# Projecting the cos and sin rows of a block by two accumulated products, in place of one product of their sum, in a hand-ordered kernel on eight cores

## The chip, the cores and the metric

One Trainium2 chip with eight NeuronCores. Each core runs the same program on one sequence of the batch of eight and writes its own part of the output; the cores exchange nothing. The metric is the device time in microseconds of the slowest core.

## The reference

```
xn  = layernorm(x)                              # x: 8 x 512 x 128, one 512 x 128 sequence per core
k   = exp(1j * 10 * (xn @ Wk));  v = xn @ Wv     # 1024 channels (16 heads of 64)
rot = exp(1j * t * freqs)
out_pos   = real(cumsum(v * rot, time) * conj(rot)) / sqrt(t + 1)
out_assoc = real(cumsum(v * conj(k shifted by one step), time) * k) / sqrt(t + 1)
s = (out_pos * gate_pos + out_assoc * gate_assoc) @ Wo
ternary_linear(x, w) = (x / (rms(x) + 1e-8)) @ ternary(w).T
g = silu(ternary_linear(gelu(ternary_linear(xn, w_up)), w_down))
result = x + s * g
```

The real part of a product of two phasors is a sum of a cos term and a sin term. It is this sum, for `out_assoc`, that the change is about.

## The kernel before

The 1024 channels are eight blocks `c` of 128, channels on the partitions and the 512 time steps in the free dimension. Even and odd steps are kept apart (`EVEN`, `ODD`, 256 columns each). Every engine has its instructions written out by hand in one fixed order, and semaphores are the only other ordering. One loop over `c` on each engine holds, in that order, the pieces of the two attention parts and of the feed-forward part.

The associative part of a block: TensorE makes `keys(c)` and `values(c)` (three products each, of split float32 halves); ScalarE converts the keys to whole turns (`whole`), VectorE takes the fraction, and ScalarE makes cos and sin in `trig` (`key_trig`). VectorE multiplies values and shifted phasors (`bind_even`, `bind_odd`), scans (`scan_assoc`) and adds (`sum_odd`). GpSimd multiplies by the phasors (`probe_assoc`, one instruction of 128x1024) and adds the sin rows to the cos rows (`sum_probed`, line 270). TensorE projects the 128x512 sum with `wo` onto `ps_out`, four products, in `project_summed(c)`, which runs one block later. For the last block GpSimd does nothing: VectorE multiplies by the phasors and TensorE projects cos and sin rows by two products each (`project_assoc` with `terms` of 2).

The position part of a block `p` ("position p") runs in loop step `c` as `POSITION_AT` has it: positions 0, 1, 2 in steps 0, 1, 2; 3 and 4 in step 3; 5 in step 4; 6 and 7 in step 5. TensorE makes `value_sums(p)`, ScalarE scales half of it (`outer_scaled(p)`, here also outer(p)), VectorE makes weights, binds and scans (`chunk_weights`, `bind_pos`, `scan_pos`), GpSimd turns back and sums (`turn_back`, `y_sum`, giving `y`), and TensorE's `project_parts(p)` multiplies with `w_part`, which ScalarE's `part_weights(p)` has made by four scalings of `wo`. After all eight, ScalarE copies `ps_parts`, and `spread` adds it to `ps_out`.

The feed-forward part is spread over the same steps: ternary weights (`sign` on ScalarE, `ternary` on VectorE), `up(r)` for four row groups `r`, Gelu in `hidden(r)` with the scale `q` (the reciprocal root mean square of the input rows, which GpSimd makes at the start), transposes `h_back(r)` on TensorE, their copies `copy_h(r)` on ScalarE, and `down()`. ScalarE's `squares(r)` sum the squares of h; their mean (semaphore `s_hms`) gets its root on GpSimd (`s_hroot`), and the reciprocal scales the final silu. `project_lags` adds a product of neighbouring time tiles to `ps_out`. At the end come `spread`, the products of the last block and of block 6, and on VectorE gate, residual and the store.

The order of TensorE's last stages before, by loop step: step 4 has values(5), keys(7), project_summed(3), project_parts(3) and (4), value_sums(6), h_back(0) to (3); step 5 has values(6), project_summed(4), project_parts(5), value_sums(7), project_lags, down; step 6 has values(7), project_summed(5), project_parts(6) and (7).

Of the kernel before, what the change touches and what calls it, by code (L numbers as in the profile page):

```python
# [88 lines left out]
def build(nc, x, params, w_k, w_v, w_v_t, w_o, w_up_t, w_down_t, out):  # L89
    ctx = ExitStack()  # L90
    with ctx:
# [3 lines left out]
        def sem(name):  # L95
            return ctx.enter_context(nc.semaphore(name))
# [80 lines left out]
        s_v, s_pd, s_outer, s_w = (sem(n) for n in ("v_done", "sums_done", "outer_scaled", "w_done"))  # L177
        s_bind, s_pscan, s_turned, s_y, s_parts = (sem(n) for n in ("pos_bound", "pos_scan", "pos_turned", "y_done", "parts_projected"))
        s_aeven, s_aodd, s_ascan, s_asum = (sem(n) for n in ("assoc_even_bound", "assoc_odd_bound", "assoc_scan", "assoc_odd_sum"))
        s_aprobe, s_asummed, s_passoc, s_last = (sem(n) for n in ("assoc_probed", "assoc_summed", "assoc_projected", "last_probed"))  # L180
        s_copied, s_out, s_res, s_fin, s_store = (sem(n) for n in ("parts_copied", "out_done", "gated", "final_done", "store_done"))

        def parity(tiles, e):
# [50 lines left out]
        def _(pool):  # L234
            def k_low(n):
                pool.wait_ge(s_wkhi, n + 1)
                nc.gpsimd.tensor_tensor(piece(wk[1], n), piece(wk_in, n), piece(wk[0], n).bitcast(F32), ALU.subtract).then_inc(s_wklo, 1)
# [25 lines left out]
                rows = assoc[:, c % NP, :, :, :].rearrange("p j e l -> p j (e l)")  # L263
                nc.gpsimd.tensor_tensor(rows, rows, trig[:, c % NT, :, :], ALU.mult).then_inc(s_aprobe, 1)  # L264

            def sum_probed(c):

                pool.wait_ge(s_aprobe, c + 1)
                rows = assoc[:, c % NP, :, :, :].rearrange("p j e l -> p j (e l)")
                nc.gpsimd.tensor_tensor(rows[:, COS, :], rows[:, COS, :], rows[:, SIN, :], ALU.add).then_inc(s_asummed, 1)  # L270

            def input_rms():

                nc.gpsimd.tensor_tensor(sd, var, half, ALU.pow).then_inc(s_q, 1)
                pool.wait_ge(s_rstd, 1)
                pool.wait_ge(s_q, 1)
                nc.gpsimd.tensor_tensor(rms, sd, rstd, ALU.mult).then_inc(s_q, 1)
                pool.wait_ge(s_q, 2)
                nc.gpsimd.tensor_tensor(rms, rms, rms_eps, ALU.add).then_inc(s_q, 1)
                k_low(0)  # L280
                pool.wait_ge(s_q, 3)
                nc.gpsimd.tensor_tensor(q, rms, neg_one, ALU.pow).then_inc(s_q, 1)

            nc.gpsimd.memset(ones[:, :], 1.0).then_inc(s_ones, 1)
            nc.gpsimd.iota(t_row[:, :], [[R, NL]], base=0, channel_multiplier=0, allow_small_or_imprecise_dtypes=True).then_inc(s_trow, 1)
# [12 lines left out]
            pool.wait_ge(s_veps, 1)  # L298
            nc.gpsimd.tensor_tensor(rstd, var_eps, neg_half, ALU.pow).then_inc(s_rstd, 1)
            input_rms()  # L300
            k_low(1)
            v_low(0)
            v_low(1)
# [3 lines left out]
            lag_weights(1)  # L307
            for c in range(CB - 1):
                probe_assoc(c)
                sum_probed(c)  # L310
                for p in POSITION_AT[c]:
                    turn_back(p)
                    y_sum(p)
                if c == 0:
                    k_low(2)
                if c == 1:
                    v_low(2)
                if c == 5:
                    pool.wait_ge(s_hms, 1)
                    nc.gpsimd.tensor_tensor(h_rms[:, 1, :], h_rms[:, 0, :], half, ALU.pow).then_inc(s_hroot, 1)  # L320

        @block.vector
        def _(dve):
# [186 lines left out]
        def _(act):  # L510
# [62 lines left out]
                nc.scalar.activation(ps_ff[n], (wu_in, wd_in)[n][:, :], ACT.Sign).then_inc(s_sign, 1)  # L573

            def hidden(r):
                act.wait_ge(s_up, r + 1)
                nc.scalar.activation(h[:, r, :], ps_ff[r % 2], ACT.Gelu, scale=q[:, r:r + 1]).then_inc(s_gelu, 1)

# [39 lines left out]
            for c in range(CB):  # L618
                if c + 2 < CB:
                    key_trig(c + 2)  # L620
                if c + 3 < CB:
                    whole(c + 3)
                if c == 0:
                    v_high(1)
                for p in POSITION_AT[c][1:]:
                    if c != 3:
                        outer_scaled(p)
                if c == 1:
                    rotor_abs(1)
                    rotor_trig(1)  # L630
                    lag_high()
                    magnitudes(0)
                    magnitudes(1)
                if c == 2:
                    part_weights(3)
                    part_weights(4)
                    rotor_abs(2)
                    rotor_trig(2)
                    sign(0)
                    sign(1)  # L640
                if c == 3:
                    hidden(0)
                    hidden(1)
                    outer_scaled(POSITION_AT[3][1])
                    hidden(2)
                    outer_scaled(POSITION_AT[4][0])
                    hidden(3)
                    nc.scalar.activation(warm[:, :], warm[:, :], ACT.Silu)
                if c == 4:
                    for r in range(R):  # L650
                        copy_h(r)
                    squares(0)
                if c == 5:
                    for r in range(1, R):
                        squares(r)
                    act.wait_ge(s_hss, R)
                    nc.scalar.mul(h_rms[:, 0, :], h_sum[:, :], 1.0 / FF).then_inc(s_hms, 1)
                if c + 1 < CB and c != 3 and POSITION_AT[c + 1]:
                    outer_scaled(POSITION_AT[c + 1][0])
                if c + 1 in (1, 2, 5, 6, 7):  # L660
                    part_weights(c + 1)
                if c == 6:
                    act.wait_ge(s_hroot, 1)
                    nc.scalar.activation(h_rms[:, 2, :], h_rms[:, 1, :], ACT.Identity, bias=RMS_EPS).then_inc(s_heps, 1)
                    act.wait_ge(s_parts, CB)
                    nc.scalar.copy(parts[:, :, :].rearrange("p n m -> p (n m)"), ps_parts).then_inc(s_copied, 1)
# [3 lines left out]
        def _(pe):  # L670
# [34 lines left out]
                                            start=(c == 0 and side == 0), stop=(c == CB - 1), skip_group_check=True)  # L705
                last.then_inc(s_parts, 1)

            def project_assoc(c, e, rows, terms):

                for a in range(2):  # L710
                    for j in range(terms):
                        last_product = nc.tensor.matmul(ps_out[:, 2 * a + e, :], rows[:, j, :].rearrange("p (l a) -> p a l", a=2)[:, a, :], wo[:, c, :],  # L712
                                                        start=(c == 0 and e == EVEN and a == 0), stop=(c == CB - 1 and j == SIN), skip_group_check=True)
                return last_product

            def project_summed(c):
                pe.wait_ge(s_asummed, c + 1)
                for e in (EVEN, ODD):
                    last_product = project_assoc(c, e, assoc[:, c % NP, :, e, :], 1)
                last_product.then_inc(s_passoc, 1)  # L720

            def lag_products(n):
# [21 lines left out]
                last.then_inc(s_up, 1)  # L744

            def h_back(r):
                if r < 2:
                    pe.wait_ge(s_gelu, r + 3)
                else:
                    pe.wait_ge(s_hT, r - 1)  # L750
                for f in range(FB):
                    last = nc.tensor.transpose(ps_ff[r % 2][:, f * P:(f + 1) * P], h[:, r, f * P:(f + 1) * P], ident)
                last.then_inc(s_hback, 1)
# [38 lines left out]
            for c in range(CB):  # L792
                if c + 1 < CB:
                    values(c + 1)
                if c + 3 < CB:
                    keys(c + 3)
                if c == 0:
                    lag_products(0)
                if c == 1:
                    pe.wait_ge(s_rr, 3)  # L800
                if 0 < c < CB - 1:
                    project_summed(c - 1)
                if c == 2:
                    pe.wait_ge(s_wabs, 2)
                    nc.tensor.matmul(ps_ff[1][:, 0:2], ones[:, :], wabs[:, :], start=True, stop=True).then_inc(s_wsum, 1)
                if c == 3:
                    up(0)
                    up(1)
                if c:
                    for p in POSITION_AT[c - 1]:  # L810
                        project_parts(p)
                for p in POSITION_AT[c][1:]:
                    value_sums(p)
                if c == 3:
                    up(2)
                if c + 1 < CB and POSITION_AT[c + 1]:
                    value_sums(POSITION_AT[c + 1][0])
                if c == 0:
                    lag_products(1).then_inc(s_lag, 1)
                if c == 3:  # L820
                    up(3)
                if c == 4:
                    for r in range(R):
                        h_back(r)
                if c == 5:
                    project_lags()
                    down()
            pe.wait_ge(s_copied, 1)
            for r in range(R):
                spread(r)  # L830
            pe.wait_ge(s_last, 1)
            project_assoc(CB - 1, EVEN, last, 2)
            project_summed(CB - 2)
            pe.wait_ge(s_last, 2)
            project_assoc(CB - 1, ODD, assoc[:, (CB - 1) % NP, :, ODD, :], 2).then_inc(s_out, 1)


def pack_params(freqs, gate):
# [23 lines left out]
```

## Time and profile before

| what | us |
|---|---|
| median of 3 timed runs | 80.87 (80.05 to 80.87) |
| profiled execution | 80.65 |
| span of its slowest core (7) | 78.9 |
| spans of the eight cores | 77.3 to 78.9 |
| busy in core 7: TensorE / VectorE / GpSimd / ScalarE | 62.6 / 61.9 / 60.7 / 54.7 |

The span runs from the first to the last instruction of a core; the device time has some 1.75 us more around it. Times of instructions are us from the start of the core's span. PE is TensorE, PEld its loads of stationary operands, DVE VectorE, ACT ScalarE, POOL GpSimd. A float32 product of TensorE leaves two records, so four products of `project_summed` are "x8"; a float32 transpose leaves one.

### The profile page before, as it was taken

To read this page: it belongs to the slowest core of one execution; us is meant where nothing else is said; L and a number is where in the kernel's file an instruction comes from. 1 tells how busy PE (TensorE), PEld (TensorE's weight loads), DVE (VectorE), ACT (ScalarE), POOL (GpSimd) and SP (SyncE) were. 2 spreads that over 40 slices of the span, in tenths; PEclk is the share of its full clock that TensorE was granted. 3 is DMA by queue.
4 is the path that set the end of the run, shared out by engine and by line. 5 is a ranking of instruction groups with operands and counts; after the bars stand their busy time and mean duration, and the time that the engine had idled before them with its cause. 6 is when DMAs were issued, how large, how long until landed. Compare 5 with 4: busy or idle time off the path is not lost.

```text
span 78.9 us, 1127 instructions; the slowest of 8 cores (77.3 to 78.9 us)
## 1 busy us (share of the span) xinstructions
PE 62.6 (79%) x303; PEld 47.1 (60%) x303; DVE 61.9 (78%) x139; ACT 54.7 (69%) x136; POOL 60.7 (77%) x69
## 2 busy tenths in 40 slices
PE   3999795599996867945999359998929999969800
PEld 1335572375653746914985227986918999769700
DVE  2199677999999989896889999899366799992160
ACT  3306787299998599999999579605897996094000
POOL 6738986995999999999709988999895869990000
PEclk9999999999999999999579995699999999999998
DMA  1368999400000000000000000000000000000004
GB/s 15 127 158 249 249 245 298 127 3 0 0 4 0 0 4 8 0 0 0 0 0 0 0 0 4 0 0 0 0 0 8 0 4 0 0 0 0 0 10 123
DMA packets 4166, 3.23 MB, mean 41 GB/s; under 512 B 320, under 2 KB 3392, under 8 KB 4160
## 3 DMA queue, kind: packets, MB, share of 16 engines
q1 hardware_dynamic: 4016, 3.15, 14.3%
q8 instruction: 2, 0.03, 0.2%
q14 instruction: 4, 0.03, 0.2%
q10 hardware_dynamic: 144, 0.02, 0.2%
HBM read 2.90 MB, written 0.26 MB: 40 GB/s over the span
## 4 chain that ended last, share of the span: by engine, by line
PE 39%; ACT 21%; DVE 20%; POOL 9%; issue 7%; DVEq 0%; ACTq 0%
PE psum L682 8%; PE psum L673 8%; PE psum L712 7%; ACT w_part L561 6%; PE psum L704 6%; PE psum L759 5%; POOL assoc L264 3%; DVE assoc L374 3%; PE psum L766 3%; DVE turn_r L327 2%; ACT turn_n L538 2%; DVE psum L367 2%; DVE assoc L378 2%; POOL assoc L270 2%; ACT trig L548 2%
## 5 line engine op out<-in xcount | busy, mean ns | idle before, releaser
L264 POOL TENSOR_TENSOR assoc<-assoc,trig 128x1024 f32<-128x1024 f32 x7 | 16.6, 2375 | 3.3 <-DVE assoc L378 3.3
L252 POOL TENSOR_TENSOR turned<-pos_s,rot 128x512 f32<-128x512 f32 x8 | 10.2, 1280 | 2.3 <-DVE pos_s L353 1.8
L712 PEld LDWEIGHTS psum<-wo,assoc 128*128 128x128 f32 x64 | 10.1, 227 | 0.7
L374 DVE TENSOR_TENSOR_SCAN assoc<-psum,assoc 128x255 f32<-128x255 f32 x16 | 10.1, 672 | 0.0
L561 ACT ACTIVATE w_part<-wo,coef 128x128 f32<-128x128 f32 x32 | 10.0, 400 | 0.0
L712 PE MATMUL psum<-wo,assoc 128*128 128x128 f32 x64 | 10.0, 310 | 0.0
L270 POOL TENSOR_TENSOR assoc<-assoc 128x512 f32<-128x512 f32 x7 | 9.3, 1333 | 0.6
L704 PE MATMUL psum<-w_part,y 128*128 128x256 f32 x32 | 8.0, 384 | 1.4 <-ACT w_part L561 1.4
L337 DVE SCALAR_TENSOR_TENSOR psum<-psum,rot,outer 128x128 f32<-128x128 f32 x16 | 4.9, 355 | 4.1 <-ACT outer L554 3.0
L682 PE MATMUL psum<-xnT_hi,wv_hi 128*128 128x512 f32 x8 | 4.2, 523 | 3.9 <-DVE psum L367 3.9
L673 PE MATMUL psum<-warm_pe 128*128 128x512 bf16 x16 | 6.2, 574 | 1.2 <-DVE warm_pe L427 1.2
L704 PEld LDWEIGHTS psum<-w_part,y 128*128 128x128 f32 x32 | 5.7, 190 | 2.2 <-issue 1.6
L538 ACT ACTIVATE turn_n<-psum 128x512 int32<-128x512 f32 x8 | 4.7, 590 | 3.2 <-PE psum L682 3.2
L367 DVE SCALAR_TENSOR_TENSOR psum<-psum,par,trig 128x512 f32<-128x512 f32 x8 | 6.0, 754 | 0.5
L359 DVE SCALAR_TENSOR_TENSOR assoc<-psum,par,trig 128x510 f32<-128x510 f32 x8 | 5.9, 741 | 0.5 <-ACT trig L548 0.5
L327 DVE SCALAR_TENSOR_TENSOR turn_r<-psum,turn_n 128x512 f32<-128x512 f32 x8 | 5.5, 682 | 1.1 <-ACT turn_n L538 1.1
L245 POOL TENSOR_TENSOR w_lag<-wo,coef 128x1536 f32<-128x1536 f32 x2 | 5.5, 2764 | 1.0 <-DVE coef L400 1.0
L554 ACT ACTIVATE outer<-psum,rot 128x128 f32<-128x128 f32 x16 | 5.0, 367 | 1.8 <-PE psum L682 1.8
L682 PE MATMUL psum<-xpd_hi,wv_hi 128*128 128x512 f32 x8 | 4.5, 562 | 1.6 <-DVE psum L337 1.2
L378 DVE TENSOR_TENSOR assoc<-psum,assoc 128x512 f32<-128x512 f32 x8 | 5.5, 690 | 0.2
L726 PE MATMUL psum<-w_lag,wvt 128*128 128x384 f32 x16 | 5.5, 485 | 0.0
L682 PE MATMUL psum<-xnT_hi,wk_hi 128*128 128x512 f32 x8 | 3.8, 480 | 1.9 <-DVE turn_r L327 1.4
(129 smaller groups left out, 165.4 us busy)
## 6 DMA issues: line engine op xcount, KB each, us to landing
wk_in<-w_k_dram SPq DMA_DIRECT2D x2, 256.0 KB, 5.9
wv_in<-w_v_dram SPq DMA_DIRECT2D x2, 256.0 KB, 4.9
wo<-w_o_dram SPq DMA_DIRECT2D x1, 512.0 KB, 6.8
wvt<-w_v_t_dram SPq DMA_DIRECT2D x1, 512.0 KB, 8.4
xt<-x_dram SPq DMA_DIRECT2D x1, 256.0 KB, 2.8
wu_in<-w_up_t_dram SPq DMA_DIRECT2D x1, 256.0 KB, 6.5
wd_in<-w_down_t_dram SPq DMA_DIRECT2D x1, 256.0 KB, 6.8
out_dram<-res SPq DMA_DIRECT2D x2, 128.0 KB, 2.2
```

Of the source, the lines that this page charges most:

```text
L252: nc.gpsimd.tensor_tensor(turned[:, :, :, :], pos_s[:, c % 2, :, :].unsqueeze(2).broadcast_to((P, 2, 2, NL)), chunk_rotors(c).unsqueeze(1) ...
L264: nc.gpsimd.tensor_tensor(rows, rows, trig[:, c % NT, :, :], ALU.mult).then_inc(s_aprobe, 1)
L270: nc.gpsimd.tensor_tensor(rows[:, COS, :], rows[:, COS, :], rows[:, SIN, :], ALU.add).then_inc(s_asummed, 1)
L327: nc.vector.scalar_tensor_tensor(turn_r[:, c % 2, :], ps_k, TURNS, turn_n[:, c % 2, :], ALU.mult, ALU.subtract).then_inc(s_r, 1)
L367: nc.vector.scalar_tensor_tensor(ps_assoc, ps_v[:, L:T].unsqueeze(1).broadcast_to((P, 2, L)), gate_assoc[:, c:c + 1], trig[:, c % NT, :, 0 ...
L374: nc.vector.tensor_tensor_scan(row, ps_assoc[:, j, 0:L - 1], row, 0.0, ALU.add, ALU.add).then_inc(s_ascan, 1)
L378: nc.vector.tensor_tensor(assoc[:, c % NP, :, ODD, :], ps_assoc, assoc[:, c % NP, :, EVEN, :], ALU.add).then_inc(s_asum, 1)
L561: nc.scalar.mul(w_part[:, c, n, :], wo[:, c, :], coef[:, c, n:n + 1]).then_inc(s_wpart, 1)
L673: nc.tensor.matmul(ps_k, warm_pe[:, 0:P], warm_pe[:, :], start=True, stop=True)
L682: last = nc.tensor.matmul(out, w[w_part][:, c * P:(c + 1) * P], data[x_part][:, :], start=(n == 0), stop=(n == 2))
L704: last = nc.tensor.matmul(ps_parts[:, side * 2 * DM:(side + 1) * 2 * DM], y[:, c % NY, side, :], w_part[:, c, 2 * side:2 * side + 2, :].re ...
L712: last_product = nc.tensor.matmul(ps_out[:, 2 * a + e, :], rows[:, j, :].rearrange("p (l a) -> p a l", a=2)[:, a, :], wo[:, c, :], start=( ...
```

## The change

`sum_probed` and its semaphore go. `project_summed(c)` waits for `probe_assoc` and has eight products instead of four, cos rows and sin rows accumulated in PSUM. Beside it these steps stand elsewhere:

- GpSimd: the reciprocal root `q` goes from the start to the end of step 2, and ScalarE waits for it before the first Gelu; the root of h's mean square goes from the end of step 5 to directly behind probe_assoc(5), ahead of turn_back(6).
- TensorE: project_lags goes from step 5 to the end of step 2; h_back(0) to the end of step 3, h_back(1) ahead of project_parts in step 4, h_back(2) and (3) behind them; down to the end of step 4.
- ScalarE: part_weights(4) behind hidden(2), part_weights(5) behind the copies in step 4, (6) and (7) in step 5; copy_h(0) into step 3; squares(0) and (1) at the end of step 4, (2) and (3) stay in step 5, behind outer(7).

```
-            def sum_probed(c):
-                pool.wait_ge(s_aprobe, c + 1)
-                rows = assoc[:, c % NP, :, :, :].rearrange("p j e l -> p j (e l)")
-                nc.gpsimd.tensor_tensor(rows[:, COS, :], rows[:, COS, :], rows[:, SIN, :], ALU.add).then_inc(s_asummed, 1)
...
             def input_rms():
...
-                k_low(0)
-                pool.wait_ge(s_q, 3)
-                nc.gpsimd.tensor_tensor(q, rms, neg_one, ALU.pow).then_inc(s_q, 1)
...
             input_rms()
+            k_low(0)
...
             for c in range(CB - 1):
                 probe_assoc(c)
-                sum_probed(c)
+                if c == 5:
+                    pool.wait_ge(s_hms, 1)
+                    nc.gpsimd.tensor_tensor(h_rms[:, 1, :], h_rms[:, 0, :], half, ALU.pow).then_inc(s_hroot, 1)
                 for p in POSITION_AT[c]:
                     turn_back(p)
                     y_sum(p)
...
-                if c == 5:
-                    pool.wait_ge(s_hms, 1)
-                    nc.gpsimd.tensor_tensor(h_rms[:, 1, :], h_rms[:, 0, :], half, ALU.pow).then_inc(s_hroot, 1)
+                if c == 2:
+                    pool.wait_ge(s_q, 3)
+                    nc.gpsimd.tensor_tensor(q, rms, neg_one, ALU.pow).then_inc(s_q, 1)
...
             def hidden(r):
+                if r == 0:
+                    act.wait_ge(s_q, 4)
...
                 if c == 2:
                     part_weights(3)
-                    part_weights(4)
...
                     hidden(2)
+                    part_weights(4)
                     outer_scaled(POSITION_AT[4][0])
                     hidden(3)
+                    copy_h(0)
                     nc.scalar.activation(warm[:, :], warm[:, :], ACT.Silu)
                 if c == 4:
-                    for r in range(R):
+                    for r in range(1, R):
                         copy_h(r)
-                    squares(0)
+                    part_weights(5)
                 if c == 5:
-                    for r in range(1, R):
+                    for r in range(2, R):
                         squares(r)
                     act.wait_ge(s_hss, R)
                     nc.scalar.mul(h_rms[:, 0, :], h_sum[:, :], 1.0 / FF).then_inc(s_hms, 1)
+                    part_weights(6)
                 if c + 1 < CB and c != 3 and POSITION_AT[c + 1]:
                     outer_scaled(POSITION_AT[c + 1][0])
-                if c + 1 in (1, 2, 5, 6, 7):
+                if c < 2:
                     part_weights(c + 1)
+                if c == 4:
+                    squares(0)
+                    squares(1)
+                if c == 5:
+                    part_weights(7)
...
-            def project_assoc(c, e, rows, terms):
+            def project_assoc(c, e, rows):
                 for a in range(2):
-                    for j in range(terms):
+                    for j in (COS, SIN):
...
             def project_summed(c):
-                pe.wait_ge(s_asummed, c + 1)
+                pe.wait_ge(s_aprobe, c + 1)
                 for e in (EVEN, ODD):
-                    last_product = project_assoc(c, e, assoc[:, c % NP, :, e, :], 1)
+                    last_product = project_assoc(c, e, assoc[:, c % NP, :, e, :])
...
             def h_back(r):
-                if r < 2:
-                    pe.wait_ge(s_gelu, r + 3)
-                else:
-                    pe.wait_ge(s_hT, r - 1)
+                pe.wait_ge(s_gelu, min(r + 3, R))
+                need(pe, s_hT, r - 1)
...
+                if c == 4:
+                    h_back(1)
                 if c:
                     for p in POSITION_AT[c - 1]:
                         project_parts(p)
+                if c == 4:
+                    h_back(2)
+                    h_back(3)
...
+                if c == 2:
+                    project_lags()
                 if c == 3:
                     up(3)
+                    h_back(0)
                 if c == 4:
-                    for r in range(R):
-                        h_back(r)
-                if c == 5:
-                    project_lags()
                     down()
```

## Rows read from the trace of the kernel before

**Rows 1.** Spans and mean granted clocks of the cores.
```profile
core 3: 78.2 us, clock 0.965
...
core 5: 77.3 us, clock 0.995
...
core 7: 78.9 us, clock 0.952
```

**Rows 2.** One stretch of core 7: length, busy of PE, PEld, DVE, ACT, POOL; PEclk.
```profile
47.00:50.00 3.00, 2.83 (x8) 2.29 (x9) 2.76 (x6) 2.97 (x6) 2.42 (x5) 0.57 0.01 3
```

**Rows 3.** Timeline of core 7, TensorE: start, us, instruction, [idle before <- releaser].
```profile
47.17 0.58 PE L682 MATMUL psum<-xnT_hi,wv_hi 128*128 128x512 f32 x1 [0.90 <-DVE psum L367]
```

**Rows 4.** The page of core 7, busy times.
```profile
PE 62.6 (79%) x303; PEld 47.1 (60%) x303; DVE 61.9 (78%) x139; ACT 54.7 (69%) x136; POOL 60.7 (77%) x69
```

**Rows 5.** Timeline of core 7, 21 to 38 us: GpSimd, TensorE, VectorE, ScalarE, VectorE.
```profile
21.23 1.27 POOL L270 TENSOR_TENSOR assoc<-assoc 128x512 f32<-128x512 f32 x1
...
25.99 0.50 PE L682 MATMUL psum<-xnT_hi,wk_lo 128*128 128x512 f32 x1 [1.05 <-POOL wk_lo L237]
...
28.76 0.56 DVE L382 TENSOR_TENSOR lag_lo<-psum,lag_hi 128x384 fp32r<-128x384 f32 x1 [0.24 <-ACT lag_hi L565]
...
33.56 2.45 ACT L561 ACTIVATE w_part<-wo,coef 128x128 f32<-128x128 f32 x8
...
37.84 0.75 DVE L392 SCALAR_TENSOR_TENSOR wu<-h,wthr,psum 128x512 fp32r<-128x512 f32 x1 [0.99 <-ACT psum L573]
```

**Rows 6.** Timeline of core 5 (full clock), TensorE, 47 to 64 us.
```profile
47.08 0.50 PE L682 MATMUL psum<-xnT_hi,wv_hi 128*128 128x512 f32 x1 [0.89 <-DVE psum L367]
...
48.56 1.09 PE L712 MATMUL psum<-wo,assoc 128*128 128x128 f32 x8
49.49 1.89 PE L704 MATMUL psum<-w_part,y 128*128 128x256 f32 x8
...
51.91 1.03 PE L752 MATMUL psum<-signed,h 128*128 128x128 f32 x8
...
57.39 1.10 PE L704 MATMUL psum<-w_part,y 128*128 128x256 f32 x4 [1.43 <-ACT w_part L561]
...
60.26 3.74 PE L759 MATMUL psum<-wd,hT 128*128 128x128 f32 x32
63.76 0.48 PE L682 MATMUL psum<-xnT_hi,wv_hi 128*128 128x512 f32 x1
```

**Rows 7.** Timeline of core 7, the tail: ScalarE's copy and VectorE's first final product.
```profile
69.06 0.59 ACT L666 COPY parts<-psum 128x512 f32<-128x512 f32 x1 [1.88 <-PE psum L704]
...
74.69 0.42 DVE L505 TENSOR_TENSOR res<-psum,gt 128x256 f32<-128x256 f32 x1 [3.09 <-PE psum L712]
```

**Rows 8.** Timeline of core 7, idle time of TensorE and of GpSimd ahead of block 4.
```profile
36.32 0.50 PE L682 MATMUL psum<-xnT_hi,wv_hi 128*128 128x512 f32 x1 [1.91 <-DVE psum L367]
...
41.23 2.38 POOL L264 TENSOR_TENSOR assoc<-assoc,trig 128x1024 f32<-128x1024 f32 x1 [2.27 <-DVE assoc L378]
```

**Rows 9.** Timeline of core 5, ScalarE: outer(7), squares(2), the mean of the squares.
```profile
59.22 0.63 ACT L554 ACTIVATE outer<-psum,rot 128x128 f32<-128x128 f32 x2 [0.41 <-PE psum L682]
...
60.55 0.63 ACT L582 ACTIVATE h_sq<-h 128x512 f32<-128x512 f32 x1
...
62.12 0.21 ACT L657 ACTIVATE h_rms<-h_sum 128x4 f32<-128x4 f32 x1
```

**Rows 10.** Timeline of core 7, GpSimd: position 3, the block after position 4, the root.
```profile
44.91 1.29 POOL L252 TENSOR_TENSOR turned<-pos_s,rot 128x512 f32<-128x512 f32 x1
...
49.84 2.36 POOL L264 TENSOR_TENSOR assoc<-assoc,trig 128x1024 f32<-128x1024 f32 x1
...
65.91 1.03 POOL L320 TENSOR_TENSOR h_rms<-h_rms,small 128x4 f32<-128x4 f32 x1
```

**Rows 11.** Timeline of core 5, VectorE: bind_odd(6).
```profile
62.11 0.76 DVE L367 SCALAR_TENSOR_TENSOR psum<-psum,par,trig 128x512 f32<-128x512 f32 x1
```

More of the change, by code:

```diff
@@ L179, in build @@
         s_aeven, s_aodd, s_ascan, s_asum = (sem(n) for n in ("assoc_even_bound", "assoc_odd_bound", "assoc_scan", "assoc_odd_sum"))
-        s_aprobe, s_asummed, s_passoc, s_last = (sem(n) for n in ("assoc_probed", "assoc_summed", "assoc_projected", "last_probed"))
+        s_aprobe, s_passoc, s_last = (sem(n) for n in ("assoc_probed", "assoc_projected", "last_probed"))
         s_copied, s_out, s_res, s_fin, s_store = (sem(n) for n in ("parts_copied", "out_done", "gated", "final_done", "store_done"))
@@ L706, in project_parts @@
                 last.then_inc(s_parts, 1)
-            def project_assoc(c, e, rows, terms):
+            def project_assoc(c, e, rows):
                 for a in range(2):
-                    for j in range(terms):
+                    for j in (COS, SIN):
                         last_product = nc.tensor.matmul(ps_out[:, 2 * a + e, :], rows[:, j, :].rearrange("p (l a) -> p a l", a=2)[:, a, :], wo[:, c, :],
-                                                        start=(c == 0 and e == EVEN and a == 0), stop=(c == CB - 1 and j == SIN), skip_group_check=True)
+                                                        start=(c == 0 and e == EVEN and a == 0 and j == COS), stop=(c == CB - 1 and j == SIN), skip_group_check=True)
                 return last_product
             def project_summed(c):
-                pe.wait_ge(s_asummed, c + 1)
+                pe.wait_ge(s_aprobe, c + 1)
                 for e in (EVEN, ODD):
-                    last_product = project_assoc(c, e, assoc[:, c % NP, :, e, :], 1)
+                    last_product = project_assoc(c, e, assoc[:, c % NP, :, e, :])
                 last_product.then_inc(s_passoc, 1)
@@ L831, in _ @@
             pe.wait_ge(s_last, 1)
-            project_assoc(CB - 1, EVEN, last, 2)
+            project_assoc(CB - 1, EVEN, last)
             project_summed(CB - 2)
             pe.wait_ge(s_last, 2)
-            project_assoc(CB - 1, ODD, assoc[:, (CB - 1) % NP, :, ODD, :], 2).then_inc(s_out, 1)
+            project_assoc(CB - 1, ODD, assoc[:, (CB - 1) % NP, :, ODD, :]).then_inc(s_out, 1)
 def pack_params(freqs, gate):
```

## Prediction

> **What bounds the kernel now.** I read the spans and clocks of the cores first, because the time is that of the slowest core. Core 7 needs 78.9 us, core 5 runs the same instructions in 77.3 and core 3 in 78.2 [rows 1]. Core 7's excess is the clock: between 47 and 50 us its granted clock averages 0.57, between the levels of 1.2 and 2.4 GHz [rows 2], after TensorE had waited 0.90 us for VectorE [rows 3]. Core 5 ran that stage at full clock, so I take TensorE's durations from core 5. So 80.65 us (span 78.9 and 1.75 around it) holds some 1.6 us that come from a slow stretch of the clock. The median of the three timed runs is 0.22 above the profiled 80.65, less than the late start of a core below, within which I leave it.
>
> Next the busy times: TensorE 62.6, VectorE 61.9, GpSimd 60.7, ScalarE 54.7 us [rows 4]. No engine bounds the whole, so I read the timeline of each engine by stage. From 15 to 46 us VectorE is the chain: its few gaps there end on ScalarE, 0.24 us before the low part of the lags and 0.99 us before the ternary weights [rows 5]. From 47 us on TensorE is nearly without a gap: core 5's queue shows one wait of 1.43 us, on ScalarE's part weights, between the values of block 5 and the down product [rows 6]. GpSimd ends none of the last waits: the copy of the parts waits for TensorE, and so does the final product on VectorE [rows 7].
>
> **What the front gains.** Taking the sum of block 0 (1.27 us) out of GpSimd's queue brings its low part of the K weights forward, for which TensorE's third keys product waits 1.05 us. ScalarE's next conversion follows that product, and the 0.24 us wait of VectorE for ScalarE's `lag_high` goes. Eight scalings of `w_part` take 2.45 us [rows 5]; moving the four of position 4 behind takes half, some 1.2 us, out of the queue ahead of `sign`, more than the 0.99 us that VectorE waits there. VectorE has no other wait before block 4, so it reaches `bind_odd(4)` 0.24 + 0.99 = 1.23 us earlier, and values(5), which waits for it, starts at 47.17 - 1.23 = 45.94 on core 7's scale. Bounds: 0.99 if only the second wait goes, about 1.3 with the releases around them.
>
> **What costs nothing there.** `project_lags` goes to block 2, in front of TensorE's 1.91 us of idle time ahead of values(4) [rows 8]; so do the doubled products of blocks 0 to 2 (0.93 us more each, below). If that idle time were gone, they would delay values(4) by the excess over 1.91. The reciprocal root `q` goes behind GpSimd's position 2, ahead of 2.27 us of idle time [rows 8]; its own wait is long over, and turn_back(3) behind it needs a scan that comes after that. ScalarE's new wait on `q` holds Gelu and all behind it, but `q` is some 1 us of work in a gap that ends before 40 us, and Gelu's input comes no earlier; without the gap it would cost at most that 1 us. `h_back(0)` waits for the third Gelu, with values(5) queued behind it, and ScalarE's copy of it holds the load of the Silu table and key_trig(6); values(5) waits for VectorE anyway, in a gap like that of 0.90 us [rows 3], and the trig tiles are first read a block later.
>
> **What the middle pays.** Here the queue order decides. I add up what TensorE has in its queue from values(5) to value_sums(7), the last product that position 7 needs, at core 5's spacing [rows 6]. Values(5) and keys(7) take 48.56 - 47.08 = 1.48. Four products of a block, eight records, took 49.49 - 48.56 = 0.93; project_summed(3) and (4) now have eight products, 1.86 each, 3.72 together. (The added product has the shape of the one it joins, so I take its spacing. The ends are nothing more at all, if its load hid fully behind its neighbour, and 1.86 more per block at half clock.) h_back(1), (2) and (3) take 1.5, since two tiles took 1.03. Project_parts(3), (4) and value_sums(6) take 51.91 - 49.49 = 2.42. Down takes 63.76 - 60.26 = 3.50; before, it stood behind value_sums(7), and now it stands ahead of values(6). Values(6) takes half of 1.48, 0.74. Project_parts(5), value_sums(7) and the release of ScalarE take 59.22 - 57.39 = 1.83 [rows 6, 9].
>
> The sum is 15.2 us; before, core 5 took 59.22 - 47.08 = 12.1 for the same stretch, with its waits. The wait of 1.43 us is gone from it, because part_weights(5) now ends some 5 us ahead of project_parts(5), and I find no other wait in the row: the copies of `hT`, which down needs, run during value_sums(6). Down is early, and nobody needs it before the silu at the end; but it holds up values(6), so `bind_even(6)` on VectorE, and value_sums(7), so ScalarE's outer(7). That starts at 45.94 + 15.2 = 61.1, against 59.22 in core 5: the front's gain is spent and 1.9 us more.
>
> **What the end pays.** ScalarE now has squares(2) and (3) behind outer(7), and GpSimd has the root of their mean, with its wait, ahead of turn_back(6). Before it stood behind y(7). ScalarE went from outer(7) to the mean in 62.12 - 59.22 = 2.90 us with three squares; a square is (62.12 - 60.55) / 2 = 0.8, so 2.1 now, and 0.2 for the mean: 63.4 [rows 9]. GpSimd, idle since probe(5), waits until then with the finished scan of position 6 behind it, takes 1.03 for the root, and then has two positions at 49.84 - 44.91 = 4.93, the time that positions 3 and 4 took [rows 10]. So y(7) is done at 63.4 + 0.1 + 1.0 + 5.0 = 69.5. TensorE finishes project_parts(7) 1.10 later (the length of four such records, [rows 6]), at 70.6; before, the copy of the parts started at 69.06. This is +1.55. Behind the copy comes the old tail of 74.69 - 69.06 = 5.63 us [rows 7], and in it project_summed(6) with its second product, +0.93: at that point TensorE runs without waiting, since `last` is ready. GpSimd's removed sum of block 6 is not what the tail waited for.
>
> The sum for core 7: +1.55 + 0.93 = +2.5, so 80.65 + 2.5 = 83.15. The slow stretch of the clock has no part in this, and so the slowest core is then the one that starts late: core 3's span is 0.9 over that of core 5 [rows 1], partly for that reason. All eight cores follow the same chain, so a late core ends late: up to 84.05. I forecast 83.7, nearer the late end, as the slowest of eight counts. TensorE's idle time between value_sums(7) and values(7), over 3 us, may lower the clock behind it, but project_parts(7) waits for y(7) anyway.
>
> **The Trainium skill against the row.** The rows show TensorE nearly gapless after 47 us while GpSimd is waiting or ahead. "Perfetto Trace Analysis", section "Identifying the Most-Contended Engine", judges TensorE by the busy share of its weight loads and the other engines by their occupancy. Here this is 60% for TensorE against 78% and 77% for VectorE and GpSimd, so by that rule work that goes from GpSimd to TensorE relieves a contended engine; its result is the third rival.
>
> **Rivals.**
> First, the clock: some core falls to the lower level in the stretch behind 46 us. Before, the idle time of 0.90 us there preceded it. Now TensorE waits there too, a little less, while from block 4 on every record counts. Price: what core 7 lost against core 5, 78.9 - 77.3 = 1.6, so 84.75 to 85.65. For it: one core of eight is enough. Against: fewer gaps.
> Second, the root's wait is covered, because the squares come sooner than I add up. Then VectorE's bind_odd(6) sets the end: 61.1 + (62.11 - 59.22) = 64.0 [rows 9, 11], 0.8 to its end, values(7) 0.74, project_summed(5) 1.86, and two part products 1.9: 69.3, so +0.25, and +0.93 in the tail: 81.8, to 82.7 with a late core.
> Third, relief (faster): GpSimd's freed 9 us let every position come out early, and TensorE's added products fit into its gaps. The front's 1.23 then reach the end, the tail pays 0.93, and no core loses the 1.6: from core 3's 78.2, 78.2 - 1.23 + 0.93 + 1.75 = 79.65. It decides if TensorE gets from values(5) to value_sums(7) in the old 12.1 us instead of 15.2; the single wait of 1.43 that it could fill is too short for 1.86 + 3.5.
>
> **How the numbers follow.** My forecast has 0.55 (83.0 to 84.3), the clock 0.2, the covered wait 0.12, relief 0.05, and 0.08 is for sums that fall short so that the effects cancel. The forecast, the clock and the covered wait are slower by over 1%: 0.87. About 1% (80.06 to 81.68) is what a measurement of this kernel tells from no change: 0.08 within it, 0.05 faster. The range takes in the covered wait below and the clock above: 81.7 to 85.7.
>
> **What the new profile would show.** Right: no wait before the ternary products; values(5) near 45.9; TensorE without a gap until value_sums(7) near 61, with down ahead of values(6); GpSimd idle for 6 us behind probe(5), ended by ScalarE's mean; TensorE idle some 3 us before values(7) and again before project_parts(7); the last VectorE products near 77. Wrong: project_summed in less than 1.8 us at full clock; the root starting before 62; a last chain through VectorE's scans instead of ScalarE's squares and GpSimd's positions.

## The result, and the profile after

| | kernel before | changed kernel |
|---|---|---|
| median of the runs | 80.87 us (80.05 to 81.06, 4 runs) | 85.32 us (85.01 to 85.58, 4 runs) |
| ratio | | 1.0592 [1.0536, 1.0649] |
| profiled execution | 80.65 us, span 78.9 | 85.31 us, span 83.6 |

The change costs 4.45 us. The forecast, 83.7 with a range of 81.7 to 85.7, had the direction, and the range holds the time; the likeliest value is 1.6 us short. Here and below a median is over all executions, while a ratio and its interval leave out those in which the cores of a die ran longer at a lower clock than the rest, or the time was over 1.5% above the fastest. These are the spans of the cores [rows 1], three of the eight.

```profile
core 0: 81.9 us, clock 0.967
...
core 5: 82.0 us, clock 0.967
...
core 7: 83.6 us, clock 0.948
```

Busy times on core 7 [rows 4]: GpSimd lost 8.7 us, as intended, TensorE gained 6.2.

```profile
PE 68.8 (82%) x359; PEld 53.7 (64%) x359; DVE 63.3 (76%) x139; ACT 54.6 (65%) x136; POOL 52.0 (62%) x62
```

The timeline of core 7, TensorE, from block 2 to values(7) [rows 3, 6, 8]:

```profile
37.53 2.04 PE L715 MATMUL psum<-wo,assoc 128*128 128x128 f32 x16
...
46.28 0.50 PE L685 MATMUL psum<-xnT_hi,wv_hi 128*128 128x512 f32 x1 [0.45 <-DVE psum L361]
...
47.77 2.04 PE L715 MATMUL psum<-wo,assoc 128*128 128x128 f32 x16
49.65 0.60 PE L753 MATMUL psum<-signed,h 128*128 128x128 f32 x4
...
53.58 3.84 PE L760 MATMUL psum<-wd,hT 128*128 128x128 f32 x32
57.17 0.47 PE L685 MATMUL psum<-xnT_hi,wv_hi 128*128 128x512 f32 x1
...
61.15 0.39 PE L685 MATMUL psum<-xpd_hi,wv_lo 128*128 128x512 f32 x1
65.28 0.80 PE L685 MATMUL psum<-xnT_hi,wv_hi 128*128 128x512 f32 x1 [3.74 <-DVE psum L361]
...
66.73 3.62 PE L715 MATMUL psum<-wo,assoc 128*128 128x128 f32 x16
70.14 2.57 PE L707 MATMUL psum<-w_part,y 128*128 128x256 f32 x8
```

Sixteen records of a doubled project_summed take 49.65 - 47.77 = 1.88 us. Down (53.58) stands ahead of values(6) (57.17), and from 46.28 to 61.5 the queue has no gap. Then comes the idle time of 3.74 us. Behind it everything is long: the same sixteen records take 70.14 - 66.73 = 3.41 us. The windows of core 7 say why (length, busy of PE, PEld, DVE, ACT, POOL, then PEclk):

```profile
58.00:61.00 3.00, 3.00 (x23) 2.85 (x22) 2.15 (x5) 0.19 (x1) 0.00 (x0) 1.00 0.00 0
...
67.00:70.00 3.00, 3.00 (x16) 3.00 (x16) 2.97 (x7) 0.00 (x0) 2.78 (x5) 0.50 0.00 0
70.00:73.00 3.00, 2.71 (x10) 1.96 (x9) 2.96 (x2) 0.26 (x1) 1.82 (x1) 0.75 0.00 0
```

TensorE ran at 2.4 GHz ahead of the idle time, at 1.2 GHz behind it. All eight cores show a granted clock of 0.50 to 0.65 between 67 and 70 us; in the kernel before, a stretch at the low level cost core 7 its 1.6 us against core 5 [rows 1, 2].

The same core from 61 us on, ScalarE, GpSimd and VectorE, in order of time [rows 7, 9 to 11]:

```profile
61.58 0.63 ACT L548 ACTIVATE outer<-psum,rot 128x128 f32<-128x128 f32 x2 [3.38 <-PE psum L685]
...
63.94 1.02 POOL L304 TENSOR_TENSOR h_rms<-h_rms,small 128x4 f32<-128x4 f32 x1 [6.50 <-ACT h_rms L654]
...
69.06 0.46 POOL L259 TENSOR_TENSOR y<-turned 128x128 f32<-128x128 f32 x1
69.47 2.34 POOL L264 TENSOR_TENSOR assoc<-assoc,trig 128x1024 f32<-128x1024 f32 x1
...
69.91 2.46 DVE L473 TENSOR_TENSOR last<-assoc,trig 128x512 f32<-128x512 f32 x1
...
72.74 0.59 ACT L669 COPY parts<-psum 128x512 f32<-128x512 f32 x1 [6.45 <-PE psum L707]
...
79.31 0.42 DVE L499 TENSOR_TENSOR res<-psum,gt 128x256 f32<-128x256 f32 x1 [5.62 <-PE psum L715]
```

Position 7 is ready at 69.06 + 0.46 = 69.5, as forecast, but the copy of the parts starts at 72.74, not 70.6: project_parts(6) and (7) begin at 70.14 and run until 72.7. They no longer wait for `y`; TensorE itself is late.

### The profile page after: what moved, and what is told of

It is laid out like the page before. It is cut to its first block, busy times and chain, and to the rows that moved or that the text cites. A ratio compares the mean times of both kernels' runs of the same rounds, so it can differ in the third digit from the quotient of the medians.

```text
span 83.6 us, 1235 instructions; the slowest of 8 cores (81.9 to 83.6 us)
## 1 busy us (share of the span) xinstructions
PE 68.8 (82%) x359; PEld 53.7 (64%) x359; DVE 63.3 (76%) x139; ACT 54.6 (65%) x136; POOL 52.0 (62%) x62
## 2 busy tenths in 40 slices
DMA packets 4167, 3.25 MB, mean 39 GB/s; under 512 B 320, under 2 KB 3392, under 8 KB 4160
## 4 chain that ended last, share of the span: by engine, by line
PE 56%; DVE 27%; issue 7%; ACT 6%; DVEq 1%; ACTq 0%
PE psum L715 18%; PE psum L685 12%; PE psum L676 8%; PE psum L707 7%; PE psum L760 5%; DVE psum L361 4%; DVE turn_r L321 3%; DVE assoc L368 3%; DVE assoc L353 3%; PE psum L767 2%; DVE pos_s L347 2%; DVE prod L340 2%; DVE assoc L372 2%; DVE psum L331 2%; PE psum L753 2%
## 5 line engine op out<-in xcount | busy, mean ns | idle before, releaser
L715 PEld LDWEIGHTS psum<-wo,assoc 128*128 128x128 f32 x120 | 16.7, 214 | 0.6
L715 PE MATMUL psum<-wo,assoc 128*128 128x128 f32 x120 | 16.8, 299 | 0.0
L252 POOL TENSOR_TENSOR turned<-pos_s,rot 128x512 f32<-128x512 f32 x8 | 10.2, 1277 | 3.1 <-DVE pos_s L347 3.0
L555 ACT ACTIVATE w_part<-wo,coef 128x128 f32<-128x128 f32 x32 | 10.1, 399 | 0.0
L368 DVE TENSOR_TENSOR_SCAN assoc<-psum,assoc 128x255 f32<-128x255 f32 x16 | 10.1, 671 | 0.0
L707 PE MATMUL psum<-w_part,y 128*128 128x256 f32 x32 | 8.7, 407 | 0.0
L707 PEld LDWEIGHTS psum<-w_part,y 128*128 128x128 f32 x32 | 6.3, 210 | 0.8
L685 PEld LDWEIGHTS psum<-xnT_hi,wv_hi 128*128 128x128 f32 x8 | 1.6, 201 | 6.2 <-DVE psum L361 5.9
L676 PEld LDWEIGHTS psum<-warm_pe 128*128 128x128 bf16 x16 | 2.1, 139 | 4.9 <-issue 3.5
```

The source lines that it names most:

```text
L252: nc.gpsimd.tensor_tensor(turned[:, :, :, :], pos_s[:, c % 2, :, :].unsqueeze(2).broadcast_to((P, 2, 2, NL)), chunk_rotors(c).unsqueeze(1) ...
L368: nc.vector.tensor_tensor_scan(row, ps_assoc[:, j, 0:L - 1], row, 0.0, ALU.add, ALU.add).then_inc(s_ascan, 1)
L555: nc.scalar.mul(w_part[:, c, n, :], wo[:, c, :], coef[:, c, n:n + 1]).then_inc(s_wpart, 1)
L676: nc.tensor.matmul(ps_k, warm_pe[:, 0:P], warm_pe[:, :], start=True, stop=True)
L685: last = nc.tensor.matmul(out, w[w_part][:, c * P:(c + 1) * P], data[x_part][:, :], start=(n == 0), stop=(n == 2))
L707: last = nc.tensor.matmul(ps_parts[:, side * 2 * DM:(side + 1) * 2 * DM], y[:, c % NY, side, :], w_part[:, c, 2 * side:2 * side + 2, :].re ...
```

## The experiments

Each kernel was run beside the kernel before, whose medians there were 80.79 (first and second group) and 80.74 (third). Root late, gap filled, down late and the first run of the products alone are the first group, on one chip; the second and third ran on another. The changed kernel, run again in the second group, gave 86.19 (85.88 to 86.71), ratio 1.0731 [1.0573, 1.0889]; it is the reference for the experiments. Differences of medians between groups are therefore rougher than the stages read below.

> The changed kernel once more, beside the next three on the same chip, since the first experiments ran on another day's chip than it did. If e3's gain came from the clock: its time here is 0.5 or more above 85.09 (the kernel with the filled gap). If the granted clock of 0.81 between 24 and 36 us that three experiments showed belongs to the chip and not to those edits, it shows here too.

Both came out: the time is 1.1 above 85.09, and the clock of 0.81 is there. It is 0.9 above its first median, and outside of the prediction's range. The profiles of all these runs, but for the one of 166.81 us below, show between 24 and 36 us a granted clock of 0.81 to 0.90; those of the kernel before and of the changed one in the first comparison show 1.00. With doubled products the way from bind_odd(3) to bind_odd(4) is longer in these profiles: 10.6 to 11.5 us by core (46.28 - 34.80 = 11.5 on core 7), against 10.2 to 10.3 in the first comparison (45.47 - 35.21 on core 7). What lowered the clock there was not found.

Most of what follows is read from two stages, measured in each core that the profile holds: from the start of bind_odd(4) on VectorE to the start of the copy of the parts on ScalarE, and from there to the first final product on VectorE.

| kernel | median | bind_odd(4) to copy | copy to product |
|---|---|---|---|
| before | 80.87 | 21.1 (cores 1, 2, 3, 5), 21.6 to 22.7 (others) | 5.6 |
| changed (first comparison) | 85.32 | 26.0 to 27.3 | 6.6 |
| root late | 86.15 | 25.8 to 27.0 | 6.6 |
| gap filled | 85.09 | 25.3 | 6.6 |
| gap filled and root late | 84.68 | 24.4 | 6.6 |
| down late | 81.53 | 21.8 | 6.6 |
| down and root late | 80.62 | 20.9 | 6.6 |
| products alone, in the old order | 83.21 | 23.0 | 6.6 |
| order alone, with sums | 81.56 | 23.4 to 24.3 | 5.6 |
| order with sums, down and root late | 77.37 | 19.2 (one core 19.9) | 6.0 (one core 5.6) |

**Root late.** In the changed kernel GpSimd's root of the mean square goes back behind position 7.

```diff
-                if c == 5:
-                    pool.wait_ge(s_hms, 1)
-                    nc.gpsimd.tensor_tensor(h_rms[:, 1, :], h_rms[:, 0, :], half, ALU.pow).then_inc(s_hroot, 1)
                 for p in POSITION_AT[c]:
                     turn_back(p)
                     y_sum(p)
+                if c == 5:
+                    pool.wait_ge(s_hms, 1)
+                    nc.gpsimd.tensor_tensor(h_rms[:, 1, :], h_rms[:, 0, :], half, ALU.pow).then_inc(s_hroot, 1)
```

> The changed kernel with the root of h's mean square back behind y(7) on GpSimd. Theory A (the prediction's): project_parts(7) waits for y(7), which the root's wait holds up; then the parts are copied some 2 us sooner and the time falls from 85.3 to about 83.3. Theory B (the clock): TensorE works at the lower level from values(7) on and reaches project_parts(7) after y(7) in most cores; then y(7) comes near 67 instead of 69.5, TensorE's row stays as it is and the time stays within 0.4 of 85.3.

Measured: 86.15 (85.92 to 86.5), ratio 1.0685 [1.061, 1.0759]; no gain. Both forecasts started from 85.3 and missed the time, theory B's by 0.45 us; its mechanism is what the trace shows. The timeline of core 2 (TensorE, GpSimd, TensorE, ScalarE):

```profile
66.54 0.80 PE L685 MATMUL psum<-xnT_hi,wv_hi 128*128 128x512 f32 x1 [3.74 <-DVE psum L361]
...
67.43 0.46 POOL L259 TENSOR_TENSOR y<-turned 128x128 f32<-128x128 f32 x1
...
67.98 3.62 PE L715 MATMUL psum<-wo,assoc 128*128 128x128 f32 x16
...
71.39 2.12 PE L707 MATMUL psum<-w_part,y 128*128 128x256 f32 x8
73.55 0.58 ACT L669 COPY parts<-psum 128x512 f32<-128x512 f32 x1 [4.44 <-PE psum L707]
```

y(7) is ready at 67.9, 3.5 us before TensorE comes to project_parts. With down early and the low clock, the root's wait ends nothing.

**Gap filled.** Fourteen warm-up products, which write nothing that is used, go into TensorE's idle time.

```diff
 for c in range(CB):
+    if c == 6:
+        pe.wait_ge(s_r, CB)
+        warm_up(14)
     if c + 1 < CB:
         values(c + 1)
```

> The changed kernel with 14 products of zeros (the form of the opening ones) into the unused bank of the keys, in TensorE's idle time ahead of values(7); the output stays as it is. Theory B: the granted clock stays at 1.00 behind 65 us, project_summed(5) takes 1.9 instead of 3.4, project_parts(6) starts near 68, and project_parts(7) now waits for y(7) near 69.5: copy near 70.6 instead of 72.7 and 83.2 to 83.9 in all. Theory A: the clock is beside the point, within 0.4 of 85.3.

Measured: 85.09 (84.45 to 85.26), 1.1 less than the changed kernel, and than root late in the same group; there is no interval for it. By the time alone theory A would hold (within 0.4 of 85.3), and theory B's 83.2 to 83.9 was missed: the new reference is 0.9 higher than the 85.3 of both. The trace decides between them: the granted clock is 1.00 in all eight cores from 65 to 73 us. TensorE on core 4:

```profile
62.60 3.20 PE L676 MATMUL psum<-warm_pe 128*128 128x512 bf16 x14
...
66.49 0.50 PE L685 MATMUL psum<-xnT_hi,wv_hi 128*128 128x512 f32 x1 [0.70 <-DVE psum L361]
...
67.29 2.04 PE L715 MATMUL psum<-wo,assoc 128*128 128x128 f32 x16
...
70.80 1.13 PE L707 MATMUL psum<-w_part,y 128*128 128x256 f32 x4 [0.60 <-POOL y L259]
```

The sixteen records take 69.17 - 67.29 = 1.88 us again, and project_parts(7) now waits for y(7), as the forecast had it. The stage is 25.3 us in all eight cores; in the changed kernel, with 26.0 to 27.3, the low clock therefore costs 0.7 to 2.0 us by core: least on cores 0, 4 and 5, whose granted clock between 65 and 67 us still averages 0.67 to 0.83, against 0.50 on the others.

**Gap filled and root late.** Both edits.

> The changed kernel with both the filled gap (14 products of zeros) and the root behind y(7). The root alone gave nothing (86.15 against 86.19), the filled gap alone 1.1 (85.09), and with the gap filled TensorE waited 0.60 us for y(7). If clock and root stand in for each other: both together give more than the sum, 84.2 to 84.6. If the root never costs with down early: 85.1.

Measured: 84.68 (84.16 to 84.97), ratio 1.0462 [1.0396, 1.0527]; 0.08 above the expected range. The stage shrinks from 25.3 to 24.4 in all eight cores. So the root's wait is worth 0.9 us where the clock stays, and nothing where it falls: the two stand in for each other. The medians differ by 0.4 only, as bind_odd(4) starts later in this profile (46.1 to 47.8 us, against 45.4 to 46.7).

**Down late.** Down goes back behind value_sums(7).

```diff
-                if c == 4:
+                if c == 5:
                     down()
```

> The changed kernel with down at the end of step 5, behind value_sums(7), where it stood before; project_lags stays in step 2. If the place of down is the cause (it holds values(6) and value_sums(7), and leaves TensorE idle later): outer(7) near 58 instead of 61.6, TensorE busy with down until about 61, no half clock behind it, the first final product near 74 on a core like 7, and a time of 80 to 81. If the doubled products are the cause (theory C): still 84 or more.

Measured: 81.53 (80.91 to 82.14), ratio 1.0134 [1.0042, 1.0226]: 4.66 less than the changed kernel, and 0.5 above the expected 80 to 81. TensorE on core 4:

```profile
58.68 3.73 PE L760 MATMUL psum<-wd,hT 128*128 128x128 f32 x32
62.92 0.50 PE L685 MATMUL psum<-xnT_hi,wv_hi 128*128 128x512 f32 x1 [0.52 <-DVE psum L361]
...
67.23 1.13 PE L707 MATMUL psum<-w_part,y 128*128 128x256 f32 x4 [0.62 <-POOL y L259]
```

Down fills the time in which values(7) waits for ScalarE and VectorE, and the clock stays at 1.00 in all eight cores. The stage falls from 25.3 (gap filled) to 21.8: down's early place costs its own length, 3.5 us, and the low clock comes on top.

**Down and root late.** Both edits.

> The changed kernel with both back: down at the end of step 5, and the root of h's mean square behind y(7). With down back, TensorE reaches project_parts(7) 0.62 us before y(7) is done, so here the root's wait does cost: 0.6 less than with down alone back, 80.7 to 81.2. If the root never mattered: 81.5.

Measured: 80.62 (79.89 to 81.94), ratio 0.9996 [0.9935, 1.0057]: as fast as before, and 0.08 below the expected range. The stage is 20.9, again 0.9 less for the root.

**Products alone.** The kernel before in its old order, with the doubled products and without the sum. One of the first four runs took 166.81 us; it was the profiled one, so the kernel was run again. Its profile records a granted clock of 1.00 on all cores, and yet TensorE's products of 512 columns lie 0.62 us apart instead of 0.23; why is unknown.

```diff
-                sum_probed(c)
...
-                pe.wait_ge(s_asummed, c + 1)
+                pe.wait_ge(s_aprobe, c + 1)
...
-                    for j in range(terms):
+                    for j in (COS, SIN):
```

> The kernel before with its own order, but without the sum on GpSimd and with the doubled products. Theory C (the products are the cost): 84.5 to 85.5. If the order makes most of the loss: TensorE pays 0.93 each for blocks 3, 5 and 6, and block 4's goes into the wait of 1.43 for the part weights; so +2 to +2.8 on a core at full clock, less what a core at half clock no longer loses: 81.5 to 83.3.

> The order of before with the doubled products and no sum on GpSimd, again, for a usable profile. Theory: in that order nothing hides the products of blocks 3, 4, 5 and 6, 0.93 each, 3.7 together, less what a core at half clock no longer loses: near 84.1, with the copies of hT, and so the part weights of position 5, moved later by block 3's products, so that the wait of 1.43 takes up nothing.

Measured: 84.03 without that run (83.94 to 84.14), ratio 1.0419 [1.0338, 1.0501], and the second time 83.21 (82.38 to 83.73), ratio 1.0294 [1.0157, 1.0432]. The first lies between the two forecasts made for it; the second is 0.9 below its own. TensorE on core 3, the second time:

```profile
49.64 2.04 PE L705 MATMUL psum<-wo,assoc 128*128 128x128 f32 x16
...
59.42 1.10 PE L697 MATMUL psum<-w_part,y 128*128 128x256 f32 x4 [0.49 <-ACT w_part L554]
...
61.05 0.22 PE L727 MATMUL psum<-lag_hi,xnT_hi 128*128 128x128 f32 x1
...
62.29 3.74 PE L752 MATMUL psum<-wd,hT 128*128 128x128 f32 x32
...
73.83 2.99 PE L705 MATMUL psum<-wo,assoc 128*128 128x128 f32 x24
```

Three blocks are projected between bind_odd(4) and the copy: 3 x 0.93 = 2.8, less what the wait for the part weights gives up, 1.43 - 0.49 = 0.94 [rows 6], is 1.9, which is what the stage gained (21.1 to 23.0). The tail gained 0.94 (5.62 to 6.56). So the first forecast had the wait right and the second, by which it takes up nothing, had it wrong: the doubled products cost what their count says, less the wait that one of them fills.

**Order alone.** The changed kernel with the sum on GpSimd and single products.

> The changed kernel's order on all engines, with the sum on GpSimd and single products as before. TensorE has 1.9 us less from values(5) to value_sums(7), which ends near 59.6, and 0.93 less in each of project_summed(5) and (6); down still stands ahead of values(6), so TensorE is still idle for over 3 us before values(7) and falls to half clock. If order and products add up: 85.3 - 3.3 = 82. If the idle time takes up what the products leave: 83 to 84.

Measured: 81.56 (81.39 to 81.74), ratio 1.0124 [1.004, 1.0209]; 0.44 below the lower forecast. TensorE on core 7:

```profile
53.70 3.84 PE L767 MATMUL psum<-wd,hT 128*128 128x128 f32 x32
...
64.47 0.59 PE L692 MATMUL psum<-xnT_hi,wv_hi 128*128 128x512 f32 x1 [3.74 <-DVE psum L368]
...
65.72 1.91 PE L722 MATMUL psum<-wo,assoc 128*128 128x128 f32 x8
```

Eight records take 67.42 - 65.72 = 1.7 us instead of 0.93. The gap and the low clock come with the order, without any doubled product.

**Order with sums, down and root late.** The parts of the order that cost nothing, with the old sum: the order-alone kernel with both late edits.

> The new order with the sum on GpSimd and single products, and with down and the root back at their old places: only the early project_lags, the spread transposes, the moved part weights and q are left of the change. TensorE has 0.93 less for each of blocks 3 to 6 than with doubled products (80.62), no gap behind value_sums(7), and VectorE sets the pace again: 77.5 to 79, faster than before by 2 to 4%. If GpSimd's sums then are late (sum of block 6 behind the root and probe): 79 to 80.

Measured: 77.37 (76.89 to 78.97), ratio 0.9554 [0.951, 0.9597]: faster than both kernels, and 0.13 below the expected range. TensorE on core 3:

```profile
55.83 1.13 PE L714 MATMUL psum<-w_part,y 128*128 128x256 f32 x4 [0.46 <-POOL y L259]
...
57.57 3.73 PE L767 MATMUL psum<-wd,hT 128*128 128x128 f32 x32
61.91 0.50 PE L692 MATMUL psum<-xnT_hi,wv_hi 128*128 128x512 f32 x1 [0.61 <-DVE psum L368]
```

The stage takes 19.2 us against 21.1. Project_lags with its 62.29 - 61.05 = 1.24 us is out of it, and TensorE's wait of 1.43 us has become one of 0.46. The front takes 9.77 us from bind_odd(3) to bind_odd(4) (46.37 - 36.59 = 9.78 on core 3) against 10.84 (core 5 of the kernel before). How these gains divide among the moves was not tried. The tail is some 0.35 us longer than before in seven cores: on core 3 the last products start at 69.29, behind GpSimd's sum of block 6, which ends at 67.64 + 1.60 = 69.24.

**The same, with doubled products in blocks 0 and 1.**

```diff
+SUMMED_FROM = 2
...
+                if c >= SUMMED_FROM:
                     sum_probed(c)
```

> As the kernel with sums and both late, but blocks 0 and 1 by doubled products without the sum, where TensorE waits for VectorE anyway and GpSimd's low part of the K weights follows 0.9 us sooner. If GpSimd's sum costs at the front: 0.2 to 0.5 less than its neighbour in this call. If VectorE alone sets the pace there: the same within 0.2; and if the granted clock falls to 0.81 with the denser products, up to 0.5 more.

Measured: 77.39 (76.9 to 78.32), ratio 0.9561 [0.9506, 0.9615]; no difference from the kernel above. But the products are not free here: a gain and a loss cancel. VectorE on core 2, the kernel above first, then this one:

```profile
28.47 0.56 DVE L383 TENSOR_TENSOR lag_lo<-psum,lag_hi 128x384 fp32r<-128x384 f32 x1 [0.30 <-ACT lag_hi L566]
```

```profile
43.15 0.62 DVE L340 SCALAR_TENSOR_TENSOR psum<-psum,rot,outer 128x128 f32<-128x128 f32 x2 [0.62 <-ACT outer L557]
```

Without the sums the wait of 0.30 us is gone, and bind_odd(3) follows bind_odd(1) in 12.8 us instead of 13.2, as the first theory had it. With the second products TensorE is busy for all 12.0 us from 24 to 36 us on core 2 (10.4 in the kernel above) and comes later to up(0); the new wait of 0.62 us follows from that, and the way from bind_odd(3) to bind_odd(4) is 10.1 to 10.4 us instead of 9.8.

**The sum of it.** By medians: 80.79; the order without down and root takes it to 77.37 (-3.4); doubled products to 80.62 (+3.25); the early root to 81.53 (+0.9); the early down, with the clock that falls behind it, to 86.19 (+4.7). The kernels stem from three groups on two chips, so these steps are good to some tenths. Of the 3.25 us for the doubled products 1.7 are in the stage (19.2 to 20.9) and 0.6 in the tail; the remaining 1.0 is in the front, in profiles with the granted clock of 0.81 there.

## Why the prediction was right and wrong

- *The front, 1.23 us*: too large. Values(5) starts at 46.28, 0.89 before the old 47.17 [rows 3], not 1.23. The wait before the ternary products is gone, but the step "what costs nothing there" missed one path: the doubled project_summed(2) (37.53, 0.93 more) delays up(0), and ScalarE's load of the Gelu table waits for that, with outer(4) behind it, so VectorE waits 0.62 us. The wait is the one that doubled products in blocks 0 and 1 alone brought above:

```profile
40.13 1.28 ACT L573 ACT_TABLE_LOAD   x1 [1.12 <-PE psum L746]
...
42.58 0.63 ACT L548 ACTIVATE outer<-psum,rot 128x128 f32<-128x128 f32 x2
```

```profile
43.29 0.62 DVE L331 SCALAR_TENSOR_TENSOR psum<-psum,rot,outer 128x128 f32<-128x128 f32 x2 [0.62 <-ACT outer L548]
```

- *TensorE's sum, 15.2 us*: right. From values(5) at 46.28 to outer(7) at 61.58 are 15.3. The two large terms hold: a second product is (1.88 - 0.93) = 0.95 a block, down was 3.5 where it was measured alone.
- *The mean, the root and y(7), 63.4 and 69.5*: y(7) at 69.5 is right by two errors that cancel. The root starts at 63.94 instead of 63.5, with the front's missing 0.34 in it, and the two positions take 4.6 us instead of 4.93. The root's wait was held to be on the path; in the changed kernel it isn't, and with the clock up it costs 0.9.
- *project_parts(7) at 70.6, +1.55 for the copy*: this is the step that failed. The text saw the idle time of over 3 us and that it "may lower the clock behind it", and priced that at nothing, since project_parts(7) "waits for y(7) anyway". That cover was thin. At full clock values(7) and project_summed(5) would take some 0.8 + 1.9 us from 65.28 on, so that TensorE, after project_parts(6), would have been ready about 0.6 us ahead of y(7). At the low level they took 70.14 - 65.28 = 4.9, 2.2 more, and the parts were done at 72.7, 2.1 after the forecast. With these 2.1 the sum for core 7 closes: 83.15 + 2.1 = 85.3. The idle time before project_parts(7), which the text gave as a sign of being right, is not there. The filled gap shows the same from the other side: without the fall the stage is 25.3 us, where the forecast had 25.5 (70.6, less bind_odd(4) at 45.94 - 0.81 = 45.13). Removing the fall gave 1.1 us in the median.
- *The tail, 6.56 us*: right, 79.31 - 72.74 = 6.57.
- *The late core, up to +0.9*: the slowest cores are now those that lose most to the clock (core 7, whose bind_odd(4) starts at 45.47, 27.3 to the copy), beside one that starts late (core 1: 46.02 and 26.8).
- *The rivals*: the first, the clock, gave the size (84.75 to 85.65) at a chance of 0.2, and the range holds the time only because this rival set its upper end. But that is luck in part, as it had another place: it looked at the wait ahead of values(5), which is now 0.45 us and lowers nothing, and at one core; it happened behind 65 us, in all eight. The second, a covered root, did not come in its own way: the squares were not sooner, the root's wait was hidden because TensorE was late, and the time was not its 81.8 to 82.7. The third, relief, fell. By "Identifying the Most-Contended Engine" in the Trainium skill's "Perfetto Trace Analysis", VectorE at 78% was the most contended engine, with GpSimd at 77% next, not TensorE with its weight loads at 60%. Here GpSimd went to 62% and TensorE's loads to 64%, and the time rose by 5.9%; in the old order, by 2.9 and 4.2%. The measurement decides: in the stages behind 46 us TensorE set the end.

## What to carry to other kernels

Work taken from an engine that ends no wait and given to the one that sets a stage costs that stage its count, less the waits that it fills (1.9 and 1.7 us of 2.8 here), however the busy shares stand. Where the receiver idles, follow its queue further than the next wait: in the last experiment the second products filled idle time of TensorE and held up a later step. A step that nobody waits for belongs where its engine would wait anyway: moved ahead, it costs its own length there and leaves a hole behind. Price the hole as well: take what follows it at the lower clock (here 1.8 times as long) and look whether the cover that you count on outlasts that.

## What was not expected of the hardware

VectorE's `last`, a product of two operands in SBUF, took 2.46 us at 69.91, beside GpSimd's probe from 69.47 to 71.81; with the root late, on core 2, the probe runs from 68.84 to 71.20, and `last` starts as it ends:

```profile
71.17 0.69 DVE L473 TENSOR_TENSOR last<-assoc,trig 128x512 f32<-128x512 f32 x1
```

It ended no wait here. "SBUF — State Buffer", section "SBUF: two separate sides", of the Trainium skill says that such a VectorE instruction and one of GpSimd that reads SBUF share a pair of ports, which the first to start holds to its end. The trace agrees: 71.81 + 0.69 = 72.5, and it ended at 72.37.

The lower granted clock between 24 and 36 us in every experiment's profile but the one of 166.81 us (0.81 to 0.90, in all eight cores) stays open.
